# A graph block on eight cores: the opening loads, tiles and order rebuilt, 9 matmuls on zeros where 18 stood

## What was changed

- The loads of `a_h` (attention weights of the heads) and `b_row` (first bias) are issued on ScalarE's queue. The adjacency comes in two loads with a semaphore each, and the neighbours' weights are loaded ahead of the own ones.
- The adjacency is converted by tile, tile 0 on VectorE and tile 1 on ScalarE, and turned over by tile. `gathered` goes over the node tiles in its outer loop and waits for one tile at a time.
- The first normalisation of batch 0 (statistics, power on GpSimd, shift) is done for each tile apart.
- For batch 0 the neighbours' products come first and open the PSUM bank; the own products close it.
- 9 matmuls on zeros open TensorE's list in place of 18, and the spreading of one head's attention vector and of the bias follow them. Two more matmuls on zeros stand after a wait for batch 0's first residual.
- The lists of all engines are in another order, from here to near the end, with some steps on another engine (x plus bias of batch 0 goes from GpSimd to VectorE, for instance), other PSUM banks and another order of the heads in each batch.

```diff
--- before.py
+++ after.py
@@ -145,15 +145,17 @@
         x_loaded = [sem(f"x_loaded{b}") for b in range(BATCHES)]
         heads_in = [sem(f"heads{h}_in") for h in range(H - 1)]
         wij_in = [sem(f"wij{f}_in") for f in range(2)]
-        adj_in, b_l0_in, a_heads_in, wo_in, late_in = (sem(n + "_in") for n in ("adj", "b_l0", "a_heads", "wo", "late"))
+        adj_in = [sem(f"adj{i}_in") for i in range(NT)]
+        b_l0_in, a_heads_in, wo_in, late_in = (sem(n + "_in") for n in ("b_l0", "a_heads", "wo", "late"))
         LATE_IN = 6 * 16
 
         constants = sem("constants")
         CONST_MEMSETS, CONST_IDENT = 4, 5
         degrees = sem("degrees")
-        AD_PSUM, BIAS_PSUM = 1, 2
+        BIAS_PSUM, AD_PSUM = 1, 2
         zeros_ready, deg_b_ready = (sem(n) for n in ("zeros_ready", "deg_b_ready"))
-        ad_full, ad_psum, mask_ready = (sem(n) for n in ("ad_full", "ad_psum", "mask_ready"))
+        ad_full = [sem(f"ad_full{i}") for i in range(NT)]
+        ad_psum, mask_ready = (sem(n) for n in ("ad_psum", "mask_ready"))
         spread_psum, columns1_ready, columns2_ready = (sem(n) for n in ("spread_psum", "columns1_ready", "columns2_ready"))
         WO_CHUNKS, WV_CHUNKS = 2, 2
         wv_hi, wo_hi, ffn_hi, ffn_lo = (sem(n) for n in ("wv_hi_done", "wo_hi_done", "ffn_hi_done", "ffn_lo_done"))
                              "y_psum", "y_ready", "yg_ready", "out_ready", "out_stored"))
 
+        NEIGHBOURS_FIRST = 1
+        GROUPS = [(0, range(i, i + 1)) for i in range(NT)] + [(b, range(NT)) for b in range(1, BATCHES)]
+
+        def group_of(b, i):
+
+            return i if b == 0 else b + NT - 1
+
         def head_landed(h):
 
@@ -226,16 +235,11 @@
                 sp.dma_start(x_all[:, 0, 1, :], x[0, P:N, :]).then_inc(x0_second, 16)
 
             def load_adjacency():
-                sp.dma_start(adj_i, adj_t.rearrange("(t p) m -> p t m", p=P)).then_inc(adj_in, 16)
-
-            def load_first_bias():
-                sp.dma_start(b_row[:, :], l0_b.unsqueeze(0)).then_inc(b_l0_in, 16)
+                for i in range(NT):
+                    sp.dma_start(adj_i[:, i, :], adj_t[i * P:(i + 1) * P, :]).then_inc(adj_in[i], 16)
 
             def load_wij(f):
                 sp.dma_start(wij[:, f], l0_wt[:, :, f, :]).then_inc(wij_in[f], 16)
-
-            def load_a_heads():
-                sp.dma_start(a_h[:, :, :, :], a_heads).then_inc(a_heads_in, 16)
 
             def load_head(h):
                 sp.dma_start(wv[:, :, NF + h * D:NF + (h + 1) * D],
@@ -255,10 +259,8 @@
 
             load_first()
             load_adjacency()
-            load_a_heads()
+            load_wij(1)
             load_wij(0)
-            load_wij(1)
-            load_first_bias()
             load(1)
             load(2)
             load(3)
-            def rstd_1(b):
-                rstd(rs1, ve1, moments1, rstd1, b)
+            def rstd_1(g):
+                b, ts = GROUPS[g]
+                t = slice(ts[0], ts[-1] + 1)
+                pool.wait_ge(moments1, 3 * g + 3)
+                nc.gpsimd.tensor_tensor(rs1[:, b, t], ve1[:, b, t], neg_half[:, t].unsqueeze(2), ALU.pow).then_inc(rstd1, 1)
 
             def rstd_2(b):
                 rstd(rs2, ve2, moments2, rstd2, b)
@@ -374,42 +379,43 @@
             setup_identity()
             rstd_1(0)
             rstd_1(1)
-            x_plus_bias(0)
             rstd_1(2)
+            x_plus_bias(1)
+            rstd_1(3)
             wv_low(0)
...
@@ -457,8 +463,10 @@
 
             def turn_adjacency():
                 pe.wait_ge(constants, CONST_IDENT)
-                pe.wait_ge(ad_full, 1)
-                turn_over(tiles(BANK_AD), adj_f).then_inc(ad_psum, 1)
+                for i in range(NT):
+                    pe.wait_ge(ad_full[i], 1)
+                    last = turn_over(tiles(BANK_AD), adj_f, range(i, i + 1))
+                last.then_inc(ad_psum, 1)
 
             def spread_bias():
                 pe.wait_ge(constants, CONST_MEMSETS)
 
             def gathered(b):
 
-                pe.wait_ge(ad_full, 1)
-                pe.wait_ge(h_full, NT * (b + 1))
-                outs = [(tiles(BANK_AH[b])[:, f, :], f == 0,
-                         [(h_f[:, j, f * P:(f + 1) * P], adj_f[:, j, :]) for j in range(NT)]) for f in range(DT)]
-                whole_products(outs).then_inc(ah_psum, 1)
+                for j in range(NT):
+                    pe.wait_ge(ad_full[j], 1)
+                    pe.wait_ge(h_full, NT * b + j + 1)
+                    for f in range(DT):
+                        last = nc.tensor.matmul(tiles(BANK_AH[b])[:, f, :], h_f[:, j, f * P:(f + 1) * P], adj_f[:, j, :],
+                                                start=(j == 0 and f == 0), stop=(j == NT - 1 and f == DT - 1))
+                last.then_inc(ah_psum, 1)
 
             def turn_h1(b):
                 pe.wait_ge(constants, CONST_IDENT)
                 pe.wait_ge(hs_ready, b + 1)
                 turn_over(tiles(BANK_H1T[b]), hs).then_inc(h1t_psum, 1)
 
+            def first_layer_part(b, fresh, side, k):
+                outs = [(tiles(BANK_X1[b])[:, i, :], fresh and i == 0,
+                         [(side[:, f, i * P:(i + 1) * P], wij[:, k, f, :]) for f in range(DT)]) for i in range(NT)]
+                last = whole_products(outs, ends=not fresh)
+                if not fresh:
+                    last.then_inc(x1_psum, 1)
+
             def own_products(b):
 
                 pe.wait_ge(wij_in[0], 16)
                 pe.wait_ge(h1t_kept, b + 1)
-                outs = [(tiles(BANK_X1[b])[:, i, :], i == 0,
-                         [(h1t[:, f, i * P:(i + 1) * P], wij[:, 0, f, :]) for f in range(DT)]) for i in range(NT)]
-                whole_products(outs, ends=False)
+                first_layer_part(b, b >= NEIGHBOURS_FIRST, h1t, 0)
 
             def neighbour_products(b):
 
                 pe.wait_ge(wij_in[1], 16)
                 pe.wait_ge(aht_kept, b + 1)
-                outs = [(tiles(BANK_X1[b])[:, i, :], False,
-                         [(aht[:, f, i * P:(i + 1) * P], wij[:, 1, f, :]) for f in range(DT)]) for i in range(NT)]
-                whole_products(outs).then_inc(x1_psum, 1)
+                first_layer_part(b, b < NEIGHBOURS_FIRST, aht, 1)
 
             def turn_h2(b):
                 pe.wait_ge(constants, CONST_IDENT)
@@ -606,196 +619,189 @@
                           for f in range(DT)]) for i in ts]
                 (whole_products(outs) if whole else products(outs, "lhs", f_lo, u + 1)).then_inc(y_psum, 1)
 
-            warm_up(18, 0)
+            warm_up(9, 0)
+            spread_a(0)
+            spread_bias()
             turn_adjacency()
             gathered(0)
-            pe.wait_ge(degrees, 2)
-            spread_a(0)
             turn_h1(0)
             spread_a(1)
-            pe.wait_ge(aht_kept, 1)
+            neighbour_products(0)
+            own_products(0)
+            gathered(1)
             spread_a(2)
-            spread_bias()
-            own_products(0)
-            neighbour_products(0)
+            pe.wait_ge(deg_b_ready, 2)
             turn_h1(1)
-            gathered(1)
+            pe.wait_ge(x1_ready, 1)
+            warm_up(2, 6)
+            gathered(2)
+            pe.wait_ge(degrees, 2)
             own_products(1)
+            turn_h1(2)
+            pe.wait_ge(aht_kept, 2)
             spread_a(3)
-            pe.wait_ge(columns1_ready, 1)
-            gathered(2)
-            pe.wait_ge(aht_kept, 2)
+            pe.wait_ge(columns1_ready, 2)
             turn_h2(0)
             neighbour_products(1)
-            pe.wait_ge(columns1_ready, 3)
-            turn_h1(2)
-            pe.wait_ge(x1_ready, 1)
-            pe.wait_ge(deg_b_ready, 2)
             features(2, 0)
             features(0, 0)
+            pe.wait_ge(aht_kept, 3)
+            features(1, 0)
             pe.wait_ge(x1_ready, 2)
-            features(1, 0)
+            rows_of(0, 0)
             pe.wait_ge(h1t_kept, 3)
-            turn_h2(1)
-            pe.wait_ge(aht_kept, 3)
-            rows_of(0, 0)
+            rows_of(1, 0)
             pe.wait_ge(wh_lo[2], 1)
-            rows_of(1, 0)
-            gathered(3)
-            pe.wait_ge(z_ready[0], 1)
+            turn_h1(3)
             own_products(2)
             neighbour_products(2)
             pe.wait_ge(z_ready[1], 1)
-            turn_h1(3)
+            turn_h2(1)
+            pe.wait_ge(z_ready[0], 1)
+            gathered(3)
             pe.wait_ge(wh_lo[0], 1)
...
+            layer2(1, 1)
+            pe.wait_ge(wh_lo[2], 3)
+            head_out(0, 2)
+            turn_p(4, 0)
             turn_p(1, 2)
-            pe.wait_ge(pt_lo[0], 3)
-            head_out(0, 2)
-            pe.wait_ge(wh_lo[2], 3)
+            pe.wait_ge(wh_lo[1], 3)
             features(0, 3)
-            pe.wait_ge(pt_lo[1], 3)
+            head_out(1, 2)
+            head_out(4, 0)
+            turn_p(2, 2)
+            layer2(3, 1)
+            layer2(2, 1)
```

(281 more changed lines are left out.)

329 lines of the change are left out of this document (122 added, 207 removed).

## What the kernel has to compute

```python
def _layernorm(x, axis=-1, eps=1e-05):
    m = jnp.mean(x, axis=axis, keepdims=True)
    v = jnp.var(x, axis=axis, keepdims=True)
    return (x - m) / jnp.sqrt(v + eps)

x: (32, 256, 256) f32, adj: (256, 256) int32 of zeros and ones

    def _L0_gnn_ref(x, adj, W, b):
        Din = x.shape[-1]
        Wi, Wj = (W[:, :Din], W[:, Din:])
        mi = jnp.einsum('bkd,od->bko', x, Wi)
        mj = jnp.einsum('bkd,od->bko', x, Wj)
        a = adj.astype(x.dtype)
        deg = a.sum(axis=1)
        out = deg[None, :, None] * (mi + b) + jnp.einsum('ij,bjo->bio', a, mj)
        return out

        def _gat_heads(x, adj, W, a):
            O = W.shape[-1]
            Wh = jnp.einsum('bnf,hfo->bhno', x, W)
            f1 = jnp.einsum('bhno,ho->bhn', Wh, a[:, :O])
            f2 = jnp.einsum('bhno,ho->bhn', Wh, a[:, O:])
            e = f1[:, :, :, None] + f2[:, :, None, :]
            e = jnp.where(e > 0, e, LEAKY_ALPHA * e)
            e = jnp.where(adj[None, None] > 0, e, NEG_INF)
            attn = jax.nn.softmax(e, axis=-1)
            return jnp.einsum('bhnm,bhmo->bhno', attn, Wh)
    # _L1_gnn_ref
        h = jax.nn.elu(_gat_heads(enc_inputs, adj, W_heads, a_heads))
        h = jnp.transpose(h, (0, 2, 1, 3)).reshape(B, N, -1)
        out = _gat_heads(h, adj, W_out[None], a_out[None])[:, 0]
        out = jax.nn.elu(out)
        ffn = jnp.maximum(out @ w1 + b1, 0.0) @ w2 + b2
        y = ffn + out
        mu = jnp.mean(y, axis=-1, keepdims=True)
        var = jnp.var(y, axis=-1, keepdims=True)
        return (y - mu) / jnp.sqrt(var + LN_EPS) * ln_gamma + ln_beta

    h = jnp.maximum(_layernorm(x, axis=-1), 0.0)
    x = x + _L0_gnn_ref(h, adj, L0_gnn_W, L0_gnn_b)
    h = jnp.maximum(_layernorm(x, axis=-1), 0.0)
    x = x + _L1_gnn_ref(h, adj, ...)
    return x
```

## Where the time went without the edit

| | before |
|---|---|
| time, median of 3 runs | 148.83 us (148.79 to 148.84) |
| the profiled execution's own time | 148.66 us |
| span of its slowest core (core 7) | 146.9 us |
| spans of the eight cores | 145.4 to 146.9 us |
| mean granted TensorE clock by core | 0.985 to 0.997 |
| TensorE matmuls busy | 137.8 us (94%), 972 instructions |
| VectorE busy | 121.3 us (83%) |
| ScalarE busy | 108.4 us (74%) |
| GpSimd busy | 50.4 us (34%) |
| TensorE's share of the chain that ended last | 86% |

### One profiled run, no edit

One profiled execution on the slowest core, in us unless ns is written; L12 is line 12 of the kernel. 1 busy time (PEld: TensorE's weight loads), 2 busy tenths in 40 slices (PEclk: granted clock), 3 DMA queues, 4 the chain that ended last, 5 costly groups with the idle time before them and its releaser, 6 DMA issues.

```text
span 146.9 us, 3188 instructions; the slowest of 8 cores (145.4 to 146.9 us)
## 1 busy us (share of the span) xinstructions
PE 137.8 (94%) x972; PEld 127.2 (87%) x972; DVE 121.3 (83%) x405; ACT 108.4 (74%) x259; POOL 50.4 (34%) x52
## 2 busy tenths in 40 slices
PE   6999999999999999999999999999999999979920
PEld 2387888998999999999999999999999999958710
DVE  2247699999989997998498999979988999974982
ACT  4236968799989999788999549989969984073500
POOL 2104786232087036430793030330202430503630
PEclk9999999999999999999999999999999999999995
DMA  5789994000000000000000000000020000020022
GB/s 100 210 236 317 250 196 94 0 2 0 0 4 2 0 0 4 2 0 0 0 4 2 0 4 0 0 2 7 0 74 0 4 0 0 0 71 4 0 71 74
DMA packets 6707, 6.38 MB, mean 43 GB/s; under 512 B 801, under 2 KB 6562, under 8 KB 6690
## 3 DMA queue, kind: packets, MB, share of 16 engines
q1 hardware_dynamic: 6690, 6.17, 15.6%
HBM read 5.12 MB, written 1.05 MB: 42 GB/s over the span
## 4 chain that ended last, share of the span: by engine, by line
PE 86%; DVE 6%; issue 3%; ACT 2%; POOL 1%; POOLq 1%; DVEq 0%; ACTq 0%
PE bank L431 36%; PE bank L440 18%; PE bank L571 12%; PE bank L449 10%; PE bank L456 5%; PE bank L530 3%; PE bank L474 1%; DVE x_all L1478 1%; POOL ob L365 1%; DVE y_yg L1454 1%; POOL rs L285 1%; POOLq L34 1%; ACT ff_h L979 1%; ACT p_all L941 0%; DVE ff_lo L1179 0%
## 5 line engine op out<-in xcount | busy, mean ns | idle before, releaser
L907 ACT ACTIVATE p_all<-z_all,negm 128x256 f32<-128x256 f32 x40 | 19.9, 506 | 0.0
L358 POOL TENSOR_TENSOR p_all<-p_all,rinv 128x512 f32<-128x512 f32 x7 | 7.9, 1126 | 30.7 <-DVE rinv L1349 30.7
L896 ACT ACTIVATE z_all<-z_all,f 128x256 f32<-128x256 f32 x40 | 17.5, 504 | 1.1 <-DVE m L1323 1.1
L1323 DVE CUSTOM_DVE_ANT_0 z_all<-bank,mask 128x256 f32<-128x256 f32 x40 | 14.6, 419 | 3.0 <-PE bank L530 2.8
L923 ACT ACTIVATE pt_hi<-bank 128x512 fp32r<-128x512 f32 x17 | 10.1, 596 | 5.4 <-PE bank L449 5.4
L431 PE MATMUL bank<-pt_hi,wh_hi 128*128 128x256 f32 x64 | 13.9, 298 | 0.0
L571 PE MATMUL bank<-wo_hi,ht_hi 128*128 128x258 f32 x64 | 13.6, 294 | 0.0
L449 PE MATMUL bank<-ident,p_all 128*128 128x128 f32 x80 | 12.2, 273 | 0.9 <-ACT p_all L907 0.8
L571 PE MATMUL bank<-wo_lo,ht_hi 128*128 128x258 f32 x64 | 12.9, 282 | 0.0
L431 PE MATMUL bank<-pt_hi,wh_lo 128*128 128x256 f32 x64 | 12.7, 279 | 0.0
L365 POOL TENSOR_TENSOR ob<-hh_all,b_r 128x512 f32<-128x512 f32 (+1 forms) x5 | 5.3, 1068 | 20.6 <-DVE hh_all L1386 12.3
(11 more groups left out here) (144 smaller groups left out, 398.4 us busy)
## 6 DMA issues: line engine op xcount, KB each, us to landing
z_all<-in_L_gnn_W_heads_dram SPq DMA_DIRECT2D x4, 256.0 KB, 7.8
hh_all<-in_L_gnn_W_out_dram SPq DMA_DIRECT2D x1, 1024.0 KB, 10.2
x_all<-in_x_dram SPq DMA_DIRECT2D x3, 256.0 KB, 6.4
out_dram<-x_all SPq DMA_DIRECT2D x3, 256.0 KB, 2.2
wij<-in_L_gnn_W_t_dram SPq DMA_DIRECT2D x2, 256.0 KB, 4.5
w_f<-in_L_gnn_w_dram SPq DMA_DIRECT2D x2, 256.0 KB, 7.5
x_all<-in_x_dram SPq DMA_DIRECT2D x2, 128.0 KB, 2.1
p_all<-in_adj_t_dram SPq DMA_DIRECT2D x1, 256.0 KB, 4.2
```

The lines of the kernel that those rows point to most:

```text
L896: nc.scalar.activation(z[h][:, i, :], z[h][:, i, :], ACT.Prelu, bias=f1, alpha=SLOPE).then_inc(leaky_ready[h], 1)
L907: last = nc.scalar.activation(p[h][:, i, :], z[h][:, i, :], ACT.Exp, bias=m, accum_out=rsum[h][:, b, i, :])
L1323: last = nc.vector.tensor_tensor_reduce(z[h][:, i, :], tiles(BANK_ROWS[k][b])[:, h % 2, :], mask[:, i, :], 1.0, -3e38, ALU.add, ALU.max, m ...
```

## Measured

Slower: a run takes 1.8% more time than it did.

The changed kernel takes 151.18 us (median of 4, 150.87 to 152.46) against 148.84 us before: a ratio of 1.0183, 95% interval 1.0148 to 1.0218. It is slower by 2.3 us.

A forecast was written before the change was run, and what follows sets the result against it. TensorE was taken to bound the kernel where the change acts, through its matmuls on zeros. Start 2.2 us earlier, less 0.6 and 0.5, gives 1.1 us; 148.8 - 1.1 - 0.3 = 147.4 us, range 145.9 to 149.2 us.

The forecast's parts named there:

- the hand-through: From 25.2 to 136 us, TensorE busy 109.60 of 110.80 us: the later reorder mostly hands the early gain through.
- the opening: Kernel start up to the first gathering: 2.2 us earlier start, less 0.6 and 0.5 us, leaves 1.1 us gained.
- Nine zeros take 3.9 us and end near 5.1 us.: TensorE's start: weight loads of neighbouring zeros start 0.43 us apart, so nine take 3.9 us, ending near 5.1 us.
- Real work starts 2.2 us earlier.: Batch 0's gathering on TensorE: by tiles it can begin near 5.5 us, its start put 2.2 us earlier.
- The slow matmuls of the start cost 0.5 us.: First gathering (1.73 us before): part of the early work runs at the zeros' slow spacing, taken as 0.5 us.
- The two added matmuls on zeros cost 0.6 us.: TensorE's early list: two new matmuls on zeros, some 0.2 to 0.4 us each, give back 0.6 us.
- The later lists win 0.3 us.: From 25.2 to 136 us: the later reorder can win at most about 1.2 us; 0.3 us is added.
- The danger is VectorE, 8.54 of 9.20 us busy before 25.2 us.: Before 25.2 us: VectorE, so loaded and given a step of GpSimd's, can't deliver earlier; no size given.
- The way to the other side: TensorE keeps its lower rate for longer, and new waits, 149.8 us.: Fewer zeros before TensorE's stops for batch 1's rows and the residual, new list order: about 149.8 us; slower 0.17.

## Looking back

### Why the prediction was wrong

It forecast 147.4 us in a range of 145.9 to 149.2 us, with a chance of 0.76 for faster. The change made the kernel slower, from 148.84 to 151.18 us.

**The main cause: one instruction of VectorE on 128x2 elements takes 2.3 us in place of 0.16, because GpSimd starts a 2.35 us instruction 0.07 us before it.** The instruction is the shift of batch 2's first normalisation, and GpSimd's is the low part of the attention weights (`wv_lo`). With one wait added to the changed kernel, by which GpSimd lets the shift go first, it took 148.93 us, ratio 1.0001 to the kernel before (0.9971 to 1.003): so this overlap makes the net loss of 2.3 us, within that interval. With 18 matmuls on zeros at the start in place of nine it is the same: 151.38 us with the overlap and 149.39 without. With GpSimd's instruction cut into halves the shift took 1.21 to 1.23 us, and the kernel 149.70 us. The Trainium skill's page "SBUF — State Buffer", section "Who interferes with whom", says that a VectorE instruction with two inputs in SBUF contends with a GpSimd instruction that reads SBUF, that the pair of ports they share is an exclusive lock, and that the order of issue decides which of two is blocked. The traces agree: 2.30 us behind the whole instruction, 1.21 behind the half, 0.16 where VectorE was first. The shift reads `mv` and `rs`, both in SBUF.

How the block reaches the end: the gathering of batch 2 needs the shift, and TensorE's new list has it ahead of the own products of batch 1, which don't, so TensorE stopped for 2.0 to 2.4 us on six of eight cores. On three of the six the granted clock then fell to its lower level, which cost 1.6 us more: from that gathering to the first matmul of the attention layer they needed 8.0 to 8.1 us, the other three 6.5.

**The step that failed is the hand-through.** The sum took 1.1 us from the opening and let it pass to the end, with VectorE's load as the only danger and nothing for a VectorE instruction that GpSimd blocks. The early gain itself was about right where neither this block nor a slow start struck. The two cores without the block reached the attention layer's first matmul at 23.0 and 23.3 us, against a median of 24.2 us before; with the wait added the median of the eight was 23.3 us in the profiled execution, and the three executions in which no core was late took 147.5 to 147.9 us. The other six cores of the changed kernel reached it at 24.9 to 27.1 us.

Point by point:

- *Nine zeros take 3.9 us and end near 5.1 us.* Right: 4.02 us, to 5.20, on core 5, and 3.41 to 4.02 us over the cores.
- *Real work starts 2.2 us earlier.* Mis-sized, and read from one core. The gathering started 1.86 us earlier on core 7 (8.40 to 6.54 us), but core 7 was the latest core of the kernel before. Over the eight cores the median moved from 7.64 to 7.00 us, by 0.65 us, and core 5's went back by 0.94 us.
- *The slow matmuls of the start cost 0.5 us.* This took a cost that single cores pay for one that all share. In the trace of the changed kernel seven cores paid nothing in the first gathering, and core 5 took 3.03 us for it in place of 1.89. The old order with nine zeros alone took 150.22 us against 148.59, 1.6 us slower: in its profiled execution three cores had spans of 145.1 to 145.3 us, below every core of the kernel before in its own (145.4 to 146.9), and three had a first gathering of 2.8 to 3.3 us and spans of 147.4 to 147.9 us. A metric of the slowest of eight takes the worst draw. The Trainium skill's page "TensorE: Matmul & The Clock Gate", section "What's actually happening", says that the array starts throttled, that activity releases it, and that the point of it varies from run to run; the traces agree: the nine zeros took 3.41 to 4.02 us by core, so core 6 had the full rate before 5 us, and core 5 had not at 10 us. (The granted clock in the rows reads 1.00 here all along; the rate shows in the spacing of the matmuls alone.)
- *The two added matmuls on zeros cost 0.6 us.* About right as a length (0.59 us on cores 0 and 7). On the cores with the blocked shift they lay in TensorE's stop and cost nothing.
- *The later lists win 0.3 us.* Wrong, and small: from the attention layer's first matmul to the end all cores needed 121.7 to 122.2 us in both kernels.
- *The danger is VectorE, 8.54 of 9.20 us busy before 25.2 us.* The right engine, and the wrong way to price it. Its load was not the trouble. What mattered was which GpSimd instruction could begin beside the shift, and whether TensorE had other work to do meanwhile.
- *The way to the other side: TensorE keeps its lower rate for longer, and new waits, 149.8 us.* In part. One core of the profiled execution kept its lower rate for longer, and there was a new wait; but what cost most was the wait itself, which had no price, and on three cores a clock that had risen and fell again behind it (the gathering of batch 2 took 3.49 to 3.65 us in place of 2.08). Those cores had spans of 148.3 to 148.9 us, and two that had the stop and kept their clock 147.0 and 147.5 us. The chance of 0.17 was too low.

What the rest of the change is worth, without the overlap: with 18 zeros as before it took 149.39 us against 148.69, 0.7 us slower, and with 13 zeros 148.28 us, 0.3% faster than before. So loading by tiles and the new order bring little, and of the three numbers of zeros 13 was best. No run tried which of the reordered steps makes the 0.7 us, but the traces with 18 zeros point to one. The new list puts one spreading and the bias (1.15 us on core 0) ahead of the first gathering. From there to the attention layer's first matmul it needs 16.0 us in place of 16.5, so of the 1.15 us about half comes back; the two added zeros take about as much as the other half (the gathering of batch 2 begins 0.5 us later for them).

### What to carry to other kernels

When a list of GpSimd has a long instruction right behind the small one that VectorE waits for, VectorE can come second by less than 0.1 us and pay for the whole long instruction, as here, where both read SBUF and VectorE has two inputs there. Let the long one wait, or put it elsewhere, and look for tiny VectorE instructions with long durations, as the profile books the block as busy time. In a program on many cores compare all cores before one is explained: cores that differ by 3 us under the same program name the cause faster than the slowest core's chain. Matmuls on zeros at the start of TensorE cost nothing until the first real work is ready; fewer of them bought some cores time here, and the slowest core, which is the metric, lost it.

### What the runs showed of the hardware

- Of a pair of instructions of GpSimd and VectorE that become ready by the same GpSimd result, GpSimd's started 0.07 us earlier, and VectorE's 128x2 instruction then lasted 2.29 to 2.30 us (0.15 to 0.16 us when first). With halves: 1.21 to 1.23 us.
- After stops of TensorE of 2.0 to 2.4 us the granted clock fell to its lower level on three cores (0.52 on core 0 from 18.4 to 20.5 us), and the gathering behind it took 3.49 to 3.65 us; on three others it took 2.08 us (granted clock 1.00 on core 7).
- In the old order with nine matmuls on zeros in front, the first gathering of eight f32 matmuls took 1.9 to 2.0 us on five cores and 2.8 to 3.3 us on three, in one execution. On two of the three the transposes ahead of it were slow too (1.09 us), and on the third they took 0.63 us, and the granted clock was 0.62 from 8 to 11 us.
